# All attention products as strips of 32 columns, self maxima by 32 queries of four chunks, and a new order of the attention steps

**Trace summary.** How to read it: one execution, slowest core, us unless ns; L and a number is a source line. 1 busy time by engine, 2 the same in 40 slices (tenths; PEclk the granted TensorE clock), 3 DMA queues, 4 the chain that set the end, 5 groups by cost and what they waited for, 6 DMA issues and landing times.

```text
span 849.0 us, 14814 instructions
## 1 busy us (share of the span) xinstructions
PE 684.6 (81%) x5391; PEld 414.9 (49%) x5396; DVE 545.8 (64%) x975; ACT 415.1 (49%) x610; POOL 188.8 (22%) x231
## 2 busy tenths in 40 slices
PE   2579999989996998999979989897886784488565
PEld 1346565655653564556644644464543442233254
DVE  6277658866864456677636874556745651679996
ACT  2324665536463444555334446433343352399775
POOL 5002131312231120310113123002002000044436
PEclk9988999999997997999988989997998786699989
DMA  7534243502622153243222432331237112000013
GB/s 215 125 106 143 54 128 81 149 3 90 165 77 61 21 170 105 46 141 78 86 50 96 109 96 69 97 95 42 70 85 211 23 42 53 0 1 2 0 65 135
DMA packets 59557, 71.83 MB, mean 85 GB/s; under 512 B 25003, under 2 KB 36447, under 8 KB 59487
## 3 DMA queue, kind: packets, MB, share of 16 engines
q1 hardware_dynamic: 53391, 68.01, 29.2%
q10 hardware_dynamic: 6096, 2.88, 1.3%
HBM read 17.74 MB, written 4.72 MB: 26 GB/s over the span
## 4 chain that ended last, share of the span: by engine, by line
PE 49%; DVE 22%; issue 8%; ACT 7%; SPq 6%; DMA 6%; ACTq 1%; POOL 1%; POOLq 0%; DVEq 0%
PE banks L630 8%; PE banks L759 7%; PE banks L667 5%; PE banks L737 5%; DVE mneg L1179 4%; PE banks L699 4%; PE banks L640 3%; PE banks L748 3%; SPq L523 3%; PE banks L670 3%; DVE xn L1143 2%; SPq L517 2%; PE banks L706 2%; PE banks L709 2%; DVE tops L1358 2%
## 5 line engine op out<-in xcount | busy, mean ns | idle before, releaser
L1179 DVE TENSOR_REDUCE mneg<-banks 128x4 f32<-128x1024 f32 (+1 forms) x128 | 145.1, 1151 | 68.0 <-PE banks L670 67.5
L974 ACT ACTIVATE big<-banks 128x1024 f32<-128x1024 f32 (+1 forms) x128 | 123.0, 974 | 105.4 <-PE banks L699 101.7
L1451 POOL TENSOR_SCALAR_AFFINE_SELECT big<-big 128x512 f32<-128x512 f32 x128 | 83.1, 650 | 391.6 <-ACT big L974 390.9
L978 ACT ACTIVATE big<-banks 77x1024 f32<-77x1024 f32 x64 | 65.3, 1020 | 86.3 <-PE banks L709 81.8
L667 PE MATMUL banks<-big 96*128 96x256 bf16 (+1 forms) x512 | 94.5, 280 | 13.4 <-DMA big<-parts 9.8
L630 PE MATMUL banks<-xnT,weights 128*128 128x512 f32 x192 | 92.9, 617 | 3.9 <-ACT big L978 3.9
L699 PE MATMUL banks<-big 99*128 99x256 bf16 (+1 forms) x512 | 79.3, 280 | 13.3 <-DMA big<-m3t 5.7
L1183 DVE TENSOR_REDUCE mneg<-banks 128x8 f32<-128x616 f32 x64 | 50.3, 793 | 57.7 <-PE banks L679 57.6
L737 PE MATMUL banks<-big 128*17 128x256 f32 (+1 forms) x1152 | 79.0, 366 | 1.0 <-POOL big L1451 0.6
L670 PE MATMUL banks<-causal,identb 128*128 128x256 bf16 x256 | 72.9, 288 | 0.0
L667 PEld LDWEIGHTS banks<-big 96*128 96x128 bf16 x512 | 47.9, 103 | 45.9 <-issue 26.6
(11 more groups left out here) (155 smaller groups left out, 1163.8 us busy)
## 6 DMA issues: line engine op xcount, KB each, us to landing
big<-parts SPq DMA_DIRECT2D x282, 128.0 KB, 2.5
oc<-sums SPq DMA_DIRECT2D x16, 512.0 KB, 4.6
oTs<-oe SPq DMA_DIRECT2D x64, 64.0 KB, 2.3
out_dram<-oTs SPq DMA_DIRECT2D x16, 256.0 KB, 2.1
xs<-in_x_dram SPq DMA_DIRECT2D x3, 1024.0 KB, 5.8
big<-oe SPq DMA_DIRECT2D x32, 64.0 KB, 2.3
oTx<-oe SPq DMA_DIRECT2D x32, 64.0 KB, 2.3
big<-kparts SPq DMA_DIRECT2D x96, 9.6 KB, 1.8
```

Of the source, the lines that this page charges most:

```text
L974: e.activation(pt[u].rearrange("p (i n) -> p i n", i=4)[:, :, 0:n], pair(p).rearrange("p j (s n) -> p (j s) n", s=2)[:, :, 0:n], ACT.Exp, ...
L1179: e.tensor_reduce(M.rearrange("p (h c) -> p h c", h=4)[:, :, c], pair(p).rearrange("p j (s n) -> p (j s) n", s=2)[:, :, lo * 128:256], AX. ...
L1451: e.affine_select(out=P[:, :, 0:128], in_=P[:, :, 0:128], compare_op=ALU.is_ge, fill=0.0, base=0, pattern=[[0, 4], [1, 128]], channel_mult ...
```

**Timings so far.**

| what | value |
|---|---|
| median of 3 runs | 855.02 us (847.9 to 858.87) |
| the profiled execution | span 849.0 us, 14,814 instructions |
| PE busy | 684.6 us (81%), 5,391 matmuls |
| PEld busy | 414.9 us (49%), 5,396 weight loads |
| DVE busy | 545.8 us (64%) |
| ACT busy | 415.1 us (49%) |
| POOL busy | 188.8 us (22%) |
| self maxima on DVE (L1179) | 145.1 us, 128 reductions of 1151 ns |
| chain of waits, by engine | PE 49%, DVE 22%, issue 8%, ACT 7%, SPq 6%, DMA 6% |

**Reference program.**

```python
# self attention: chunks of 128 queries, each against the chunk before and its own
scores = jnp.einsum('bhcqd,bhckd->bhcqk', qc, kcat) / HD ** 0.5
causal = wq[:, None] + W >= jk[None, :]
valid = ci[:, None, None] * W + jk[None, None, :] - W >= 0
scores = jnp.where(mask[None, None], scores, -jnp.inf)
attn = jax.nn.softmax(scores, axis=-1)
...
x = x + _L0_attn_ref(_layernorm(x), w_qkv, w_out)
x = x + _L0_xattn_ref(_layernorm(x), ctx, ctx, mask, Wq, bq, Wk, bk, Wv, bv, Wo, bo)   # 77 keys
x = x + _L0_ffn_ref(_layernorm(x), clip_x, clip_down, w_gate, w_up, w_down)
```

**Change tried.** A helper strips cuts a product into parts of 32 output partitions, each on a column tile of its own; all attention products but the values (which had four tiles already) go through it, the transposes of the layer norm stay whole. The transpose of the maxima becomes a product with the identity. A self maximum step no longer takes the 128 queries of one chunk: it takes 32 queries of each of four chunks. The queries are stored in that order by a rearranged view of the tokens in the query projection; strip u then reads the keys of chunk 4G + u and the one before, and of its own chunk only the first 32 to 128 keys. The causal product covers 32 columns, and the reduction reads 160 to 256 elements per head. The first chunk, with no chunk before it, reads its first key 128 times. The scores read the queries back through a view with four dimensions. LENGTH, PLACE and BEHIND have new values. The diff:

```diff
--- before.py
+++ after.py
@@ -29,19 +29,18 @@
 UNITS = {"s": NC, "x": 4}
 HALF_AT = {"s": 3, "x": 1}
 
-LENGTH = {"s": 24.5, "x": 9.6}
-PLACE = {"max s0s": (-0.001, 0.635), "max s1s": (-0.31, 0.27), "max s1x": (-0.071, 0.513),
-         "max x0x": (-0.028, 0.677), "max x1x": (-0.007, 0.064), "max x1s": (-0.75, 0.611),
-         "max s0s b": (-0.043, 0.707), "tail s": (0.072, 0.093), "tail x": (0.01, 0.12), "v s": (0.243, 0.5),
-         "v x": (0.25, 0.723), "qk s": (0.175, 0.314), "qk x": (0.1, 0.671), "bulk s": (0.009, 0.059),
-         "bulk x": (0.192, 0.576), "keys s": (0.673, 0.862), "keys x": (-0.198, -0.165), "out ss": (0.981, 1.432),
-         "out sx": (0.334, 1.069), "out xs": (1.101, 1.342), "out xx": (1.306, 1.536), "stats s": (-0.063, 0.45),
-         "stats x": (-0.433, 0.562), "third s": (0.229, 1.366), "third x": (0.284, 1.086), "score s": (0, 1),
-         "score x": (0.078, 1.077), "shift": (0.305, 1.038), "setup": (0.177, 0.8), "v first": (-0.574, 0.433),
-         "qk first": (0.482, 0.895)}
-
-BEHIND = {"scaled": 3, "turned": 3, "scaled 4": 0, "split": 1, "vmove": 0, "bulk": 13, "turnm": 3, "evac": 4,
-          "spread": 2, "gather": 2, "invert": 5, "store": 2, "widen": 8, "scale": 8, "wturn": 2, "val": 2}
+LENGTH = {"s": 20.85, "x": 8.51}
+PLACE = {"max s0s": (0.035, 0.597), "max s1s": (-0.465, 0.137), "max s1x": (0.076, 0.64), "max x0x": (-0.066, 0.607),
+         "max x1x": (-0.01, 0.153), "max x1s": (-0.609, 0.431), "max s0s b": (-0.434, 0.735),
+         "tail s": (0.053, 0.087), "tail x": (-0.033, 0.105), "v s": (0.263, 0.472), "v x": (0.354, 0.435),
+         "qk s": (0.14, 0.29), "qk x": (0.136, 0.731), "bulk s": (0.066, 0.254), "bulk x": (0.256, 0.634),
+         "keys s": (0.646, 0.797), "keys x": (-0.149, -0.122), "out ss": (1.191, 1.451), "out sx": (0.169, 1.003),
+         "out xs": (1.229, 1.521), "out xx": (1.284, 1.545), "stats s": (-0.277, 0.34), "stats x": (-0.644, 0.529),
+         "third s": (-0.164, 1.439), "third x": (0.218, 1.084), "score s": (-0.026, 1.024), "score x": (0.037, 1.059),
+         "shift": (-0.33, 1.48), "setup": (0.257, 0.719), "v first": (-0.955, 0.353), "qk first": (0.681, 1.752)}
+
+BEHIND = {"scaled": 5, "turned": 1, "scaled 4": 0, "split": 1, "vmove": 0, "bulk": 36, "turnm": 2, "evac": 3,
+          "spread": 0, "gather": 3, "invert": 5, "store": 7, "widen": 2, "scale": 8, "wturn": 8, "val": 2}
 
 
 
@@ -572,6 +571,13 @@
             def free(s):
                 return [read_out(t) for t in dict.fromkeys(at_bank[s][1])]
 
+            def strips(to, k, q, start, stop, w=128):
+
+                for u in range(0, w, 32):
+                    z = min(u + 32, w)
+                    t = e.matmul(to[u:z], k[:, u:z], q, start=start, stop=stop, tile_position=(0, u), skip_group_check=True)
+                return t
+
             for s in plan:
                 k = s[0]
                 if s in at_bank:
@@ -607,8 +613,7 @@
                     e.wait_ge(a_turnw, 16)
                     e.wait_ge(d_ctx, NB)
                     for z in range(2):
-                        t = e.matmul(bank(p)[:, 0:NB * KX], xw[:, 0, z, f * 128:f * 128 + 128], ctxT[:, z, :],
-                                     start=(z == 0), stop=(z == 1))
+                        t = strips(bank(p)[:, 0:NB * KX], xw[:, 0, z, f * 128:f * 128 + 128], ctxT[:, z, :], z == 0, z == 1)
                     t.then_inc(t_keys, 1)
                 elif k == "turned":
                     _, kind, b, c0 = s
@@ -627,8 +632,10 @@
                     e.wait_ge(a_xnT, 2 * n_of["turned", kind, b, 4 * blk])
                     w = wq_of(job, z)
                     for i in range(2):
-                        t = e.matmul(bank(p), w[:, i, :], xnT[T][:, i, blk * 512:blk * 512 + 512],
-                                     start=(i == 0), stop=(i == 1))
+                        tokens = xnT[T][:, i, blk * 512:blk * 512 + 512]
+                        if kind == "s" and z == 0:
+                            tokens = tokens.rearrange("p (t a b) -> p a t b", t=4, a=4)
+                        t = strips(bank(p), w[:, i, :], tokens, i == 0, i == 1)
                     t.then_inc(t_qk, 1)
                 elif k == "v":
                     _, job, c0 = s
@@ -637,17 +644,16 @@
                         e.wait_ge(a_wqkv, 3)
                     for c in range(c0, c0 + 4):
                         for i in range(2):
-                            t = e.matmul(bank(p)[:, (c - c0) * 128:(c - c0) * 128 + 128],
-                                         xnT[0][:, i, c * 128:c * 128 + 128],
-                                         wqkv[:, i, 2 * D + f * 128:2 * D + f * 128 + 128], start=(i == 0), stop=(i == 1))
+                            t = strips(bank(p)[:, (c - c0) * 128:(c - c0) * 128 + 128], xnT[0][:, i, c * 128:c * 128 + 128],
+                                       wqkv[:, i, 2 * D + f * 128:2 * D + f * 128 + 128], c == c0 and i == 0, i == 1)
                     t.then_inc(t_v, 1)
                 elif k == "xkeys":
                     _, b, f = s[1]
                     e.wait_ge(a_turnw, 16)
                     e.wait_ge(d_ctx, NB)
                     for i in range(2):
-                        t = e.matmul(bank(p)[0:KX, 0:128], ctxT[:, i, b * KX:b * KX + KX],
-                                     xw[:, 1, i, f * 128:f * 128 + 128], start=(i == 0), stop=(i == 1))
+                        t = strips(bank(p)[0:KX, 0:128], ctxT[:, i, b * KX:b * KX + KX], xw[:, 1, i, f * 128:f * 128 + 128],
+                                   i == 0, i == 1, KX)
                     t.then_inc(t_xv, 1)
                 elif k == "max":
                     _, job, g, c = s
@@ -660,32 +666,43 @@
                         if n_of[s] == 1:
                             e.wait_ge(p_set, 4)
                             e.wait_ge(d_set, 1)
-                        lo = 1 if c == 0 else 0
+                        G, a = divmod(c, 4)
+                        own = 32 * a + 32
                         for j in range(2):
                             for i in range(2):
                                 hh = 2 * j + i
-                                e.matmul(bank(p, j)[:, i * 256 + lo * 128:i * 256 + 256], Q[0:96, hh, c * 128:c * 128 + 128],
-                                         K[0:96, hh, (c - 1 + lo) * 128:(c + 1) * 128], start=(i == 0), stop=False,
-                                         skip_group_check=True)
-                            t = e.matmul(bank(p, j).rearrange("p (s n) -> p s n", s=2)[:, :, 128:256], identb[:, :],
-                                         causal[:, :].rearrange("p (a n) -> p a n", a=1).to_broadcast([128, 2, 128]),
-                                         start=False, stop=True, skip_group_check=True)
+                                for u in range(4):
+                                    q = Q[0:96, hh, c * 128 + 32 * u:c * 128 + 32 * u + 32]
+                                    to = bank(p, j)[32 * u:32 * u + 32, i * 256:i * 256 + 128 + own]
+                                    k0 = (4 * G + u) * 128
+                                    if k0:
+                                        e.matmul(to, q, K[0:96, hh, k0 - 128:k0 + own], start=(i == 0), stop=False,
+                                                 tile_position=(0, 32 * u), skip_group_check=True)
+                                    else:
+                                        e.matmul(to[:, 0:128], q, K[0:96, hh, 0:1].to_broadcast([96, 128]), start=(i == 0),
+                                                 stop=False, tile_position=(0, 0), skip_group_check=True)
+                                        e.matmul(to[:, 128:128 + own], q, K[0:96, hh, 0:own], start=False, stop=False,
+                                                 tile_position=(0, 0), skip_group_check=True)
+                            for u in range(4):
+                                late = causal[:, 32 * u:32 * u + 32].rearrange("p (s n) -> p s n", s=1)
+                                t = e.matmul(bank(p, j)[32 * u:32 * u + 32, :].rearrange("p (s n) -> p s n", s=2)[
+                                    :, :, 96 + own:128 + own], identb[:, 32 * u:32 * u + 32], late.to_broadcast([128, 2, 32]),
+                                    start=False, stop=True, tile_position=(0, 32 * u), skip_group_check=True)
                     else:
                         e.wait_ge(d_mask, 2)
                         for j in range(2):
                             for i in range(4):
-                                e.matmul(bank(p, j)[:, i * KX:i * KX + KX], Q[0:96, i, (c + j) * 128:(c + j) * 128 + 128],
-                                         xks[r][0:96, i, :], start=(i == 0), stop=False, skip_group_check=True)
-                            t = e.matmul(bank(p, j)[:, 0:4 * KX].rearrange("p (s n) -> p s n", s=4), identb[:, :],
-                                         maskq[:, c + j:c + j + 1, :].to_broadcast([128, 4, KX]),
```

(44 more changed lines are left out.)

**Outcome.** The kernel now needs 3.5% less time.

| | us, median | ratio to before, 95% interval |
|---|---|---|
| before | 855.4 (4 runs, 847.9 to 858.9) | |
| changed | 826.9 (4 runs, 818.1 to 832.1) | 0.965 [0.959, 0.972] |

A forecast was written before the change was run, and what follows sets the result against it. TensorE was taken to bound the kernel between about 60 and 700 us, its microsecond counting 0.8. The sum was 855 - 38 - 9 - 5 + 4 = 807 us, 8 times in 10 between 768 and 850.

The forecast's parts named there:

- the terms that were added up: Kernel time: tiles 38 us, self maxima 9 us and VectorE 5 us saved, cross maxima 4 us added.
- the term put at nothing: The new order of the steps, counted as nothing in the sum.
- TensorE bounds the kernel, and a microsecond of it counts 0.8: Between about 60 and 700 us TensorE is busy 92 us of 100, others wait for its banks; its microsecond counts 0.8.
- 0.25 us for the way in and out of the tiles, 48 us in all: At 128 self and 64 cross value steps 0.25 us goes each: 48 us of TensorE, 38 us of the kernel.
- Self maxima 12 us less on TensorE: Self maxima, 128 x 6 times: four strips cost some 15 ns less than the whole product; 12 us, 9 of the kernel.
- by 13% as said: Self maxima on VectorE: 832 elements read for 960, 13% of 145 us, about a quarter in the chain: 5 us.
- Cross maxima 4 us more, fp32 products unchanged: Cross maxima of 77 columns: 92 ns in place of 84, all rise by 4 us; fp32 products stay bound by their stream.
- The way to slower: 45 ns from strip to strip: Bf16 maxima and scores: four strips take 180 ns, not 107, some 2,200 products gain 70 ns each: 931 us; slower 0.13.

The follow-up runs named there:

- shorter products: New order alone, with value products in pieces of 64 moving columns and query, key, output and cross score products in pieces of 128, no strips: 838.0 us.
- added issues: New order alone, plus one more 4-byte DMA on SyncE ahead of each of the 63 sets of six query or key loads: 816.5 us.
- the kernel with waits on GpSimd: New order alone, plus some 15,400 GpSimd instructions that only wait for semaphores long passed, ahead of self score and at cross score steps: 1617.2 us.

**Why the forecast direction came true, but not for the reasons given.**

807 us were forecast, 826.9 measured, from 855.4. The main cause of the measured gain is the new order of the attention steps, which the prediction counted as nothing. With the order alone the kernel took 808.3 us against 853.9, 0.948 [0.941, 0.955]. The rest of the change gave part of that back: the whole of it takes 826.9 us. That the time lies inside the forecast range of 768 to 850 us is luck: the terms that were added up brought nothing on the old order, and the term put at nothing brought more than the whole gain.

- **TensorE bounds the kernel, and a microsecond of it counts 0.8.** This step failed, and with it the sum. With strips and new maxima on the old order TensorE was busy 641.5 us in place of 684.6, and the time was 854.8 against 853.9 us. The idle time of TensorE rose by 47 us: some 18 of it are waits that end just behind a fetch of its own instructions, 13 waits for the loads of queries and keys, the rest is spread. Nor did less work pay where there were few more fetches (65 against 44): with the new maxima alone on the new order TensorE's work (its time without idle time, at full clock) was 21 us less, and the time 809.5 against 808.3 us. Being busy 92 of 100 us in its best stretch was read as the bound; but TensorE was idle for 147 us of the span and lost 53 more to the lower clock, and its steps wait in turn for DMAs, reductions and outputs. The chain of waits, half of it TensorE, is no price list: it goes through whatever ran at the time.
- **0.25 us for the way in and out of the tiles, 48 us in all.** The mechanism was right, the size was not. The median block of 8 value products went from 0.56 to 0.44 us, and the median whole product in front of it took 0.20 us where others take 0.11. At the 168 blocks, some of them two steps long, that would be 37 us. But at equal clock and in the same order, the value and score products together fell only from 226 to 199 us, by 27. It is worth nothing in time, by the point above.
- **Self maxima 12 us less on TensorE.** They went from 95 to 72 us with their causal products, at equal clock from 86 to 67. Of these 19 us, 15 are the causal products, which were priced like the others but whose strips stream 64 columns in place of 256; the others gave 4, as a strip followed the one before after 21 ns where 23 were forecast, while the whole product took 112 ns and not 107. VectorE's reductions went from 145.1 to 126.6 us, by 13% as said. With these maxima and whole products elsewhere the kernel took 809.5 us, the same as without them.
- **Cross maxima 4 us more, fp32 products unchanged.** The first took 54 us in place of 47 with their masks. The 84 ns that the prediction gave a whole product of 77 columns were its busy time with what overlaps; from start to start it takes 38 ns, and the four strips in its place some 50. Four strips of an fp32 product of 512 columns took 452 ns in place of 447, as said.
- **The way to slower: 45 ns from strip to strip.** It didn't come: 12 ns for strips of 77 columns and 25 ns for those of 256 were measured in bf16.
- **What was overlooked: 9,300 more products are 18,600 more instructions that have to be fetched.** The prediction counted the strips as time in TensorE alone. TensorE's code went from 44 to 117 fetches of 16 KB. They cost in two ways. TensorE itself seems to wait for them, by the trace and by no run of its own: in the changed kernel 18 of its waits, 14.6 us in sum, end 1.2 to 1.6 us after such a fetch has landed, in the kernel before none. And a DMA issue of SyncE beside such a fetch takes about 1.02 us, otherwise 0.59; SyncE's issues grew from 373 to 407 us, so that loads of queries and keys come later and TensorE waits. With strips and the old maxima on the new order the kernel took 819.9 us where whole products took 808.3. That more instructions stretch the issues is shown without any strip, by shorter products (89 fetches, 391 us of issues). How the price of 12 us divides is not shown: TensorE's waits behind its fetches are 3.5 us of it in the profiled execution, 28 us of added issues brought some 8 us, within the noise of the two ratios, and shorter products cost 30 us, of which the issues explain but a part. The Trainium skill, TensorE: Matmul & The Clock Gate, section HAM oscillation, says that waits for DMAs bring TensorE back to the low clock and that the loss is paid each time. The traces agree in that the clock fell seven times between 71 and 542 us with strips, five of them behind waits for DMAs, and never with whole products in the same order.

What the order does is only partly settled. With no product changed, TensorE's work stays (634 against 631 us), while its idle time falls from 147 to 121 us and what the low clock costs from 53 to 39 us. LENGTH and PLACE alone gave 835.9 us, BEHIND alone 860.2, against 849.0 for the kernel before on that chip. The places remove the wait of the output products (17 to 4 us) and open others at the scores, which the new distances in BEHIND close (22 to 8 us in front of self scores). BEHIND alone shortens the waits at the self scores as well (13 to 8 us), but lengthens those at the transposed maxima (9 to 22). Which of the some eighty numbers do this was not tried.

**What to carry to other kernels.**

A share of 80% busy with idle stretches all over the span doesn't make an engine the bound; before pricing less work on it, ask what each of its waits waits for, and run the shorter work with the old order of steps: here 43 us less of it brought nothing. Where a change brings several parts and a new schedule, run the schedule alone: here the kernel with only that is 18 us faster than the one with everything. Splitting products multiplies instructions, and their fetches have to be set against what the split saves, in the waits of the engine itself and, where an in-order DMA queue feeds it, in the issues of that queue.

**What the runs showed of the hardware that was not expected.**

- A DMA issue on SyncE lasts 0.59 us, but 0.9 to 1.2 us on average while a 16 KB fetch of TensorE's instructions (q8) is under way, in all kernels here. The 8 KB fetches of GpSimd (q14) hardly touch it: 0.66 us.
- TensorE seems to run out of its own code at times. With strips and new maxima on the old order 18 of its waits, 17.7 us in sum and up to 3.0 us each, end 1.3 to 1.6 us after a 16 KB fetch has landed; in the kernel before, with 44 fetches in place of 117, none does.
- At 2.4 GHz the strips of 77 moving bf16 columns followed one another after 12 ns, each with its own weight load, where whole products of 77 columns took 38 ns, so that the four strips in place of one take longer, some 50 ns; four strips of 256 columns took 4 x 25 ns, a whole product 110 ns.
- Instructions on GpSimd that wait for semaphores long passed took up to some 78 ns each: 60 of them, of two waits each, stood ahead of a select that came after 4.66 us of idle time, the median of the 128 (timeline of the kernel with waits on GpSimd):

```profile
203.47 0.64 POOL L1459 TENSOR_SCALAR_AFFINE_SELECT big<-big 128x512 f32<-128x512 f32 x1 [4.66 <-ACT big L973]
```
